# Attention in a hybrid layer: a 0/1 product of the exponentials on VectorE instead of mask matmuls, and value products dealt out between the heads

### What does this kernel compute?

```python
i = jnp.arange(n)[:, None]
j = jnp.arange(n)[None, :]
mask = (j % 32 == 0) | (jnp.abs(i - j) <= 64)
...                                                  # 16 heads of 8 features
scores = jnp.einsum('bhid,bhjd->bhij', q, k) * scale
scores = jnp.where(mask, scores, -jnp.inf)
attn = jax.nn.softmax(scores, axis=-1)
out = jnp.einsum('bhij,bhjd->bhid', attn, v)
out = out.transpose(0, 2, 1, 3).reshape(b, n, d)
return out @ w_out + b_out
```

### What was edited?

VectorE multiplies the exponentials of a head, in place, by a table of ones and zeros (`seen`, 128x896 f32), after taking the smaller of the exponential and 2. The heads in `by_pe` keep their mask matmuls: all in batch 0, the even ones in batches 1 and 5, the first eight in batch 6, none elsewhere. The value products of a group are dealt out: `far_sums` after the next group's first head, then tile 0, tiles 1 and 2, tile 3 after the second, third and fourth; those of the last group follow the last head. The masks stand on VectorE ahead of `att_normalise` of the step, and in steps 1 and 5 the statistics stand between them.

```diff
+        ALL, EVEN, EARLY = range(NH), range(0, NH, 2), range(NH // 2)
+        seen = xn[:, :, :, :].rearrange("p a t d -> p (a t d)")[:, 0:REACH]
...
-                    if h_ == 2 * R + 1:
+                    if h_ == 3 * R:
                         sums(0)
...
-                    for c in range(2):
+                    for c in range(2 if h_ in by_pe else 0):
                         nc.tensor.matmul(sc[:, 2 * c:2 * c + 2, :], identb[:, :],
                                          band_k[:, None, :].to_broadcast([P, 2, BAND]), start=True, stop=False,
                                          skip_group_check=True)
...
-                                              qs[at:at + TM, p, h_ // 2, q0 + lo:q0 + hi], start=False, stop=True,
+                                              qs[at:at + TM, p, h_ // 2, q0 + lo:q0 + hi], start=h_ not in by_pe, stop=True,
...
-                    pe.wait_ge(a_e, NH * b + R * (g + 1))
-                    for kt in range(TB):
+                def near_sums(g, tiles):
+                    q, e = g // 2, g % 2
+                    own = [h_ for h_ in range(R * g, R * (g + 1)) if h_ in by_pe]
+                    if 0 in tiles:
+                        if own:
+                            pe.wait_ge(a_e, NH * b + own[-1] + 1)
+                        if len(own) < R:
+                            pe.wait_ge(a_mk, NH * (b - 1) + R * (g + 1))
+                    for kt in tiles:
...
-                    if h_ > R and h_ % R == 1:
-                        sums(h_ // R - 1)
+                    if g and r == 0:
+                        far_sums(g - 1)
+                    elif g:
+                        near_sums(g - 1, ((), (0,), (1, 2), (3,))[r])
                     if counts and h_ == 3:
                         moe_counts(counts, 0)
-                    if h_ == 2 * R + 3:
+                    if h_ == 3 * R + 1:
                         att_spread(b, 0, last)
-                sums(G - 1)
+                far_sums(G - 1)
+                near_sums(G - 1, range(TB))
...
+            def att_masks(b, by_pe=(), along={}, slots=pt):
+
+                if set(by_pe) >= set(ALL):
+                    return
+                count = 0
+                for h_ in range(NH):
+                    count += 1
+                    if h_ not in by_pe:
+                        dve.wait_ge(a_e, NH * b + h_ + 1)
+                        vec.scalar_tensor_tensor(out=slots[h_ % SLOTS], in0=slots[h_ % SLOTS], scalar=2.0, in1=seen,
+                                                 op0=ALU.min, op1=ALU.mult).then_inc(a_mk, count)
+                        count = 0
+                    if h_ in along:
+                        along[h_]()
...
-            def att_step(b, p, inputs=True, between=None, route=None):
+            def att_step(b, p, inputs=True, between=None, route=None, by_pe=(), along={}):
+                att_masks(b, by_pe, along)
                 if between:
                     between[0]()
                 att_normalise(b, 0)
...
-                    att_step(1, 1, True, [lambda: (statistics(k, 1), variances(k, 1)), lambda: None, lambda: normalise(k, 1)])
+                    att_step(1, 1, True, [lambda: None, lambda: None, lambda: normalise(k, 1)], None, EVEN, along_heads(k, 1))
...
+                    att_masks(B - 1, (), {}, pt_end)
                     att_normalise(B - 1, 0)
```

More of the change, by code:

```diff
@@ L376, in hybrid_layer_kernel @@
         a_e = sem("a_e")
+        a_mk = sem("a_mk")
         a_ef = sem("a_ef")
@@ L555, in attention_loads @@
                     sp.wait_ge(s_z[c], 16)
-                loads.append((den_pick, att_consts[:, 2 * BAND + L:]))
+                loads.append((den_pick, att_consts[:, 2 * BAND + L:2 * BAND + L + P]))
+                loads.append((seen, att_consts[:, 2 * BAND + L + P:]))
                 for dst, src in loads:
@@ L819, in att_next @@
                     att_split_max(b, p)
-                pool.wait_ge(a_w, 16 * 10)
+                pool.wait_ge(a_w, 16 * 11)
                 nc.gpsimd.tensor_copy(consts_b[:, :], consts_f).then_inc(a_cst, 1)
@@ L1162, in _ @@
                     att_step(0, 0, 0)
-                    att_step(1, 1, 1, True, {10: lambda: deviations_by_logs(k, 1)}, lambda: transposed(k, 1, 6))
+                    att_step(1, 1, 1, True, {14: lambda: deviations_by_logs(k, 1)}, lambda: transposed(k, 1, 6))
                     with act.Fori(1, B // 2 - 2) as i:
@@ L1169, in _ @@
                     follow = k + 1 < len(stages)
-                    att_step(B - 3, 1, B // 2 - 1, True, {10: lambda: deviations_by_logs(k + 1, 0)} if follow else None,
+                    att_step(B - 3, 1, B // 2 - 1, True, {14: lambda: deviations_by_logs(k + 1, 0)} if follow else None,
                              (lambda: transposed(k + 1, 0, 6)) if follow else None)
@@ L1461, in att_project_first @@
                 if part == 0:
-                    pe.wait_ge(a_w, 16 * 10)
+                    pe.wait_ge(a_w, 16 * 11)
                     pe.wait_ge(a_cst, 7 + 2 * R)
@@ L1553, in att_max, with att_heads @@
                 mm.then_inc(a_mt, 1)
-            def att_heads(b, p, k, last, counts=None, slots=pt):
+            def att_heads(b, p, k, last, counts=None, slots=pt, by_pe=()):
                 TM = TR + 3
@@ L1589, in near, with far_sums @@
                         mm = nc.tensor.matmul(sc[:, kt, lo:hi], ks[at:at + TM, p, h_ // 2, ts(kt, P)],
-                                              qs[at:at + TM, p, h_ // 2, q0 + lo:q0 + hi], start=False, stop=True,
+                                              qs[at:at + TM, p, h_ // 2, q0 + lo:q0 + hi], start=h_ not in by_pe, stop=True,
                                               skip_group_check=True)
                     mm.then_inc(a_t, 1)
-                def sums(g):
+                def far_sums(g):
                     q, e = g // 2, g % 2
-                    acc = bank[6 + q]
                     if counts and g == 2:
@@ L1603, in sums @@
                         pe.wait_ge(a_ot, PAIRS * b + q - 1)
-                    nc.tensor.matmul(acc[:, :], vs_[:, p, g, :], pts[:, g % 2, :], start=(e == 0), stop=False,
+                    nc.tensor.matmul(bank[6 + q][:, :], vs_[:, p, g, :], pts[:, g % 2, :], start=(e == 0), stop=False,
                                      skip_group_check=True)
-                    pe.wait_ge(a_e, NH * b + R * (g + 1))
-                    for kt in range(TB):
+                def near_sums(g, tiles):
[7 more added lines that the diff above has]
+                    for kt in tiles:
                         lo, hi = reach[kt]
@@ L1612, in sums @@
                             h_ = R * g + r
-                            mm = nc.tensor.matmul(acc[32 * r:32 * r + 2 * VA, q0 + lo:q0 + hi],
+                            mm = nc.tensor.matmul(bank[6 + q][32 * r:32 * r + 2 * VA, q0 + lo:q0 + hi],
                                                   va[:, p, PAIRS * kt + q, r, VA * e:VA * (e + 2)],
@@ L1616, in sums @@
                                                   start=False, stop=(e == 1 and kt == TB - 1), skip_group_check=True)
-                    mm.then_inc(a_pv, R)
+                    if TB - 1 in tiles:
+                        mm.then_inc(a_pv, R)
                 pe.wait_ge(a_ml[p], 96 * (k + 1))
                 for h_ in range(NH):
-                    if h_ % R == 0:
-                        far(h_ // R)
+                    g, r = h_ // R, h_ % R
+                    if r == 0:
+                        far(g)
                     near(h_)
-                    if h_ > R and h_ % R == 1:
-                        sums(h_ // R - 1)
+                    if g and r == 0:
+                        far_sums(g - 1)
+                    elif g:
+                        near_sums(g - 1, ((), (0,), (1, 2), (3,))[r])
                     if counts and h_ == 3:
                         moe_counts(counts, 0)
-                    if h_ == 2 * R + 3:
+                    if h_ == 3 * R + 1:
                         att_spread(b, 0, last)
-                sums(G - 1)
+                far_sums(G - 1)
+                near_sums(G - 1, range(TB))
             def att_spread(b, q, last, n_bank=0):
@@ L1655, in att_out, with att_step @@
                 mm.then_inc(a_op, 1)
-            def att_step(b, p, k, project=True, between=None, counts=None):
-                att_heads(b, p, k, False, counts)
+            def att_step(b, p, k, project=True, between=None, counts=None, by_pe=()):
+                att_heads(b, p, k, False, counts, by_pe=by_pe)
                 att_scores(b + 1, 1 - p, k + p, between)
@@ L1724, in _ @@
                     att_project(1, 1)
-                    pe.wait_ge(a_w, 16 * 10)
-                    att_step(0, 0, 0)
+                    pe.wait_ge(a_w, 16 * 11)
+                    att_step(0, 0, 0, by_pe=ALL)
                     def second_half():
@@ L1731, in second_half @@
                         transposes(k, 1, 6)
```

(33 more changed lines are left out.)

### What does the profiler show before the change?

How to read it: one execution, slowest core, us unless ns; L and a number is a source line. 1 busy time by engine, 2 the same in 40 slices (tenths; PEclk the granted TensorE clock), 3 DMA queues, 4 the chain that set the end, 5 groups by cost and what they waited for, 6 DMA issues and landing times. The chain is left out here.

```text
span 1727.9 us, 24548 instructions
## 1 busy us (share of the span) xinstructions
PE 1477.8 (86%) x7732; PEld 765.1 (44%) x7757; DVE 1018.6 (59%) x1711; ACT 729.0 (42%) x1158; POOL 701.5 (41%) x492
## 2 busy tenths in 40 slices
PE   5888988988756599969987899899898798998995
PEld 2333433433332366646643334334343245665664
DVE  6999999999978333225452854643646614432443
ACT  4556655664622244324524244234233244443442
POOL 4678778768637306460025101101102420161752
PEclk8999999999978699989997999999998879999998
DMA  6223122212710212131323032032022020122233
GB/s 175 100 77 117 74 74 74 74 53 89 123 49 24 85 34 84 46 95 42 70 55 89 2 56 53 6 56 57 20 37 59 29 72 22 42 85 39 69 82 96
DMA packets 110133, 111.76 MB, mean 65 GB/s; under 512 B 28130, under 2 KB 100964, under 8 KB 105428
## 3 DMA queue, kind: packets, MB, share of 16 engines
q1 hardware_dynamic: 101620, 93.12, 20.5%
q0 software_dynamic: 8416, 17.38, 3.3%
HBM read 77.48 MB, written 32.59 MB: 64 GB/s over the span
## 5 line engine op out<-in xcount | busy, mean ns | idle before, releaser
L699 POOL TENSOR_TENSOR dbu<-u,wd_sb 128x1024 f32<-128x1024 f32 x128 | 300.4, 2352 | 113.3 <-DVE h L1883 110.1
L2057 DVE TENSOR_TENSOR hid<-sg,score 128x512 f32<-128x512 f32 x156 | 107.1, 687 | 285.6 <-PE score L1395 276.5
L1337 PE MATMUL score<-hc,ident 128*128 128x512 f32 x512 | 256.5, 625 | 5.3 <-DVE gated L1860 5.3
L1883 DVE TENSOR_TENSOR_SCAN h<-bank,dbu 128x512 f32<-128x512 f32 x176 | 209.1, 1210 | 24.1 <-ACT bank L1004 12.1
L1004 ACT ACTIVATE bank<-dt,a_neg 128x512 f32<-128x512 f32 x176 | 120.4, 687 | 171.0 <-DVE h L1883 161.4
L1412 PEld LDWEIGHTS bank<-wd_sb,hidT 128*128 128x128 f32 x1248 | 152.9, 193 | 48.5 <-issue 48.1
L1412 PE MATMUL bank<-wd_sb,hidT 128*128 x1248 | 166.8, 277 | 3.9 <-ACT hidT L1035 3.3
L1035 ACT ACTIVATE hidT<-score 128x512 f32<-128x512 f32 x156 | 93.0, 596 | 181.4 <-PE score L1403 180.0
L1395 PE MATMUL bank<-wg_sb,xgT 128*128 x312 | 167.6, 620 | 2.0 <-ACT xgT L1021 2.0
L2191 DVE RECIPROCAL otn<-bank 128x512 f32<-128x512 f32 x16 | 53.7, 3358 | 188.6 <-PE bank L1645 188.6
L1395 PE MATMUL score<-wu_sb,xgT 128*128 x312 | 163.0, 604 | 0.0
(11 more groups left out here) (256 smaller groups left out, 2233.3 us busy)
## 6 DMA issues: line engine op xcount, KB each, us to landing
wd_sb<-b_rows SPq DMA_DIRECT2D x32, 1024.0 KB, 4.7
xg<-sorted_x SPq DMA_DIRECT2D x156, 64.0 KB
sorted_y<-y_sb SPq DMA_DIRECT2D x117, 64.0 KB, 1.6
qk_parts<-qk_p SPq DMA_DIRECT2D x8, 768.0 KB, 3.8
qs<-qk_parts SPq DMA_DIRECT2D x96, 64.0 KB
ks<-qk_parts SPq DMA_DIRECT2D x96, 64.0 KB
wd_sb<-in_L_ffn_Wdown_dram SPq DMA_DIRECT2D x2, 2048.0 KB, 9.9
sorted_x<-zeros SPq DMA_DIRECT2D x1, 2574.0 KB, 28.0
```

The costliest lines, as they stand in the source:

```text
L699: nc.gpsimd.tensor_tensor(dbu[:, n % 2, :, :], u[:, p, :, :], b_sb[:, n % (2 * QUAD), None, :].to_broadcast([P, J, L]), ALU.mult).then_inc ...
L1337: mm = nc.tensor.matmul(bank_y[j][:, :], ident[:, :], hc[:, q, j, :], start=(n == 0), stop=(n == NS - 1))
L1883: vec.tensor_tensor_scan(h[:, n % 2, j, :], decay[(J * n + j) % DECAYS][:, :], dbu[:, n % 2, j, :], 0.0, ALU.mult, ALU.add).then_inc(s_h, 1)
L2057: vec.tensor_tensor(hid[:, p, :], sg[:, p, :], bank[2 + p][:, :], ALU.mult).then_inc(s_hd, 1)
```

### What were the times without the change?

| what | value |
|---|---|
| median of three runs | 1724.01 us |
| the profiled execution's own time | 1729.76 us |
| its span | 1727.9 us |
| granted TensorE clock, mean | 0.928 |
| TensorE, VectorE, ScalarE, GpSimd busy, share of the span | 86%, 59%, 42%, 41% |
| mask matmuls of the heads, count in the span | 256 |
| value products (128x32 weights), count | 1024 |
| attention's heads, first and last mask matmul | 921.2 and 1422.8 us |
| granted clock, 1070 to 1100 us (heads) and 1280 to 1310 us (scores, step 5) | 1.00 and 0.89 |

### What happened to the run time?

Slower: a run takes 1.4% more time than it did.

The changed kernel took 1746.93 us, the median of four runs (1743.39 to 1752.40), and the kernel before 1721.34 us beside it (four runs, 1718.07 to 1734.39). The ratio is 1.0137, 95% interval 1.0076 to 1.0198: slower, where 1709 us was forecast.

A forecast was written before the change was run, and what follows sets the result against it. TensorE was taken to bound the heads, ScalarE the first group. Net gains of 16 + 6 + 2 - 4 = 20 us, taken as 15 for imperfect waits, gave 1709 us, range 1696 to 1724.

The forecast's parts named there:

- The sum is 20 us: Whole kernel: net gains 16 + 6 + 2 less 4 give 20 us; 15 taken because some engine waits fit less smoothly.
- In the heads TensorE is the bound, a group costs 5.4 us: Attention heads: a four-head group without masks takes TensorE about 5.4 us, against 4.7 us for the other two engines.
- By about 1 us in the first group, where ScalarE becomes the bound: First head group: masks come off the path by only about 1 us, as no value products fill the time.
- VectorE's instruction takes about 1.15 us: VectorE's new mask instruction, 896 columns: about 1.15 us, scaled from 512 columns in 742 ns.
- The rival that was named: Masks near 1.8 us through GpSimd interference, VectorE the bound at 29 us a batch, 1745 us; slower by over 1%: 0.06.
- The last mask costs 0.8 us, the late reciprocal about 1.2 us: End of each all-VectorE-masked batch: last value products wait about 0.8 us, maxima start about 1.2 us later again.
- Steps 1 and 5 lose 2 us each: Batches 1 and 5: 3.7 us gained, 5.8 us lost to reciprocal, product and layer norm before the maxima; 2 us net loss.
- Batch 0 is unchanged: Batch 0 of the attention: no gain and no loss expected.

### Why was the prediction wrong?

**The main cause, which the prediction did not have: TensorE's clock.** The kernel became slower, 1746.93 us against 1721.34 us, where 1709 us (1696 to 1724) was forecast. The prediction took every saved matmul at the full clock and had no term for the clock at all; that step failed. The change takes the mask matmuls from 88 heads, about 0.54 us each, 47 us of TensorE work, and TensorE then ran 191 us of the attention at 1.2 GHz, where it had been 109 us. At half clock the bound engine does about half the work in a given time: the same group of four heads takes 9.97 us at half clock and 5.59 us at full clock. So 82 us more of it cost up to 82 / 2 = 41 us. The profiled span grew by 18.7 us; without those 41 us it would have shrunk by some 22 us. The Trainium skill, "TensorE: Matmul & The Clock Gate", section "Terms", puts the penalty in the same way, as the half-clock time times one half. The traces agree: in one variant two steps with the same matmuls took 57.6 and 65.9 us, 8.3 us apart, with 17.1 us more at half clock in the second.

Two runs show it. With the mask matmuls of those heads left out, VectorE doing nothing in their place and the value products dealt out, the kernel took 0.9972 (0.9937 to 1.0007) of the time before, with 181 us at half clock, where it has 96 us with the products dealt out alone. About 41 us of path work was gone and 5 us came out. And with the changed kernel's first four heads of each batch keeping their mask matmuls, 11 us more work, the ratio fell from 1.0137 to 0.999 (0.9916 to 1.0064), with 143 us at half clock.

**The terms, as estimates from one trace of each kernel.** With half of the half-clock time taken off, the attention takes 481 us before, 493 us with the value products dealt out alone, 448 us with the mask matmuls then left out, and 457 us in the changed kernel, where VectorE masks. So dealing cost up to 12 us, the mask matmuls gave 45 us, VectorE's masks and what waits behind them cost 9 us, and the clock took back 41 us: 17 us longer in sum, as measured (536 to 553 us).

**"The sum is 20 us": near 24 us without the clock, but partly by luck.** The prediction gave back about 21 us for VectorE's masks and the late reciprocal and maxima, and nothing for dealing out the products; the runs show about 9 and up to 12.

**"In the heads TensorE is the bound, a group costs 5.4 us": right at full clock.** A group takes 5.59 us, where it was 7.47 us with mask matmuls. At half clock it takes longer than it did with them.

**"By about 1 us in the first group, where ScalarE becomes the bound": right, and its consequence was missed.** With the masks left out the first group of step 3 took 4.2 us, and 4.9 us before. TensorE waits for ScalarE there, 1.0 us and more at a time. In steps 3 and 4 of the changed kernel the clock falls ahead of that group, in the output product, and stays low for 17.1 us, until the third group. With the masks left out and VectorE idle it falls in the first group itself, 1.6 us after a wait of 1.65 us for ScalarE. Keeping the mask matmuls in that group left the heads of steps 3 and 4 at full clock; at half clock ahead of them are then 3.4 us a step.

**"VectorE's instruction takes about 1.15 us": right,** 1.09 us (one of the 88 took 1.82). The rival that was named, masks of 1.8 us with a time of 1745 us, did not come; that its time is near the measured one is chance.

**"The last mask costs 0.8 us, the late reciprocal about 1.2 us": right in mechanism and near in size.** The wait for the last mask was 0.62 us. The scores of the next batch also wait for the reciprocal to have read its bank, 1.64 us of idle TensorE a step, 9.6 us over six of them; the prediction let only the maxima wait. With the same matmuls, masking on VectorE in addition made steps 3 and 4 longer by 3.8 and 3.1 us (66.9 and 66.6 against 63.1 and 63.5), of which half-clock time explains up to 3.4 and 1.8 us.

**"Steps 1 and 5 lose 2 us each": wrong by far.** They grew by 5.0 and 16 us (65.2 to 70.2, 71.9 to 87.9). In step 5 34 us more ran at half clock, worth up to 17 us, and 10.3 of the 16 us went with the first group's masks restored. The 5.7 us that stayed cannot be laid on VectorE's order alone, as the step grew by 4.2 us with the products dealt out alone and VectorE in its old order. The 5.8 us that the prediction charged for the reciprocal, its product and the layer norm of these steps is not worked out there; in step 5 they take 8.4 us, from the last mask to the start of the maxima.

**"Batch 0 is unchanged": wrong.** Step 0 grew from 71.5 to 74.5 us, and to 75.6 us with the products dealt out alone. The dealing moved the sum over heads two heads later, and VectorE's reciprocal with it (948.96 to 951.26 us). In that step twenty additions of the expert layer's results follow it ahead of the maxima, which then begin without any idle time before them. The prediction put the price of dealing at nothing without a reason.

Left open: what makes the clock fall at a given place, and why it then stays low for 3.4 us in one trace and 27 us in another. From one run of a kernel to the next it moves.

### What carries over to other kernels?

Before work is taken off TensorE, look where the granted clock stands: matmuls that look like waste may be what holds 2.4 GHz, and without them the gain can be paid back. Price each saving at both levels. If a lightened stretch waits for another engine, try leaving the removable matmuls there, where they cost least, and take them away where the engine is full; and when work is put on another engine, look for what that engine used to release early, here a reciprocal that frees a bank.

### What did the runs show of the hardware?

**Back-to-back matmuls did not bring the full clock back.** With the mask matmuls left out, TensorE was busy for 12.00 of 12.00 us in two successive windows, and the clock was 0.50 in both; the stretch lasted 27 us. What ran there were mostly products of 51 rows, far products of 128 rows and value products on 32 columns of the array. In the same place of the kernel with the first group's masks kept it was busy 11.85 and 11.51 us of 12, at clock 1.00, and from the second group on these are the same products. So neither the busy time in the profile nor the kind of product tells here which level is granted; each trace kept its level over these windows. The Trainium skill, "TensorE: Matmul & The Clock Gate", section "Loop structure matters more than you think", has dense matmuls stay at full speed and blames long waits. These rows agree in part: a wait of 1.65 us ended 1.6 us before the fall, but 24 us without a gap did not undo it.

**The same program spreads by its clock.** The kernel before took 1714.99 us at a mean clock of 0.938 and 1733.32 us at 0.921 on one chip; the changed kernel with the first four and last two heads masked on TensorE alone took 1725.62 us at 0.920 and 1764.26 us at 0.898. An effect of one per cent on such a kernel has to be read step by step, with the clock beside it.
